# Where the split queries are staged at the start of a gated attention kernel, and the order of its first loads

**Trace summary.** One profiled execution on the slowest core, in us unless ns is written; L12 is line 12 of the kernel. 1 busy time (PEld: TensorE's weight loads), 2 busy tenths in 40 slices (PEclk: granted clock), 3 DMA queues, 4 the chain that ended last, 5 costly groups with the idle time before them and its releaser, 6 DMA issues.

```text
span 1129.8 us, 33888 instructions
## 1 busy us (share of the span) xinstructions
PE 1072.0 (95%) x13294; PEld 875.5 (77%) x13294; DVE 782.3 (69%) x2178; ACT 774.7 (69%) x1389; POOL 650.3 (58%) x635
## 2 busy tenths in 40 slices
PE   4589999999999999999999999999899999899997
PEld 3478999999899998989989989795587787454553
DVE  6557777777777777777777777646566665687777
ACT  5457767677777776767777676545355555898996
POOL 3578888888888888888888887635511110000000
PEclk9989999999999999999999999999999999999999
DMA  8664444444545346345435534149179992232121
GB/s 229 209 187 118 138 144 121 130 148 130 121 134 156 108 130 169 99 130 161 120 116 158 135 103 132 43 151 199 48 172 215 215 200 50 51 66 57 35 67 24
DMA packets 167725, 144.62 MB, mean 128 GB/s; under 512 B 37472, under 2 KB 143376, under 8 KB 167568
## 3 DMA queue, kind: packets, MB, share of 16 engines
q1 hardware_dynamic: 166560, 137.09, 46.4%
q10 hardware_dynamic: 1008, 5.38, 1.5%
HBM read 76.28 MB, written 8.09 MB: 75 GB/s over the span
## 4 chain that ended last, share of the span: by engine, by line
PE 88%; SPq 3%; DVE 3%; issue 2%; POOL 2%; ACT 2%; DMA 1%; ACTq 0%; DVEq 0%
PE ps_t L1788 25%; PE ps_o L1803 15%; PE ps_s L1778 13%; PE ps_s L1079 4%; PE ps_o L1046 4%; PE ps_m L1746 3%; PE ps_s L992 3%; PE ps_t L753 3%; PE ps_t L1020 2%; PE ps_t L1094 2%; PE ps_m L1094 2%; PE ps_o L1094 2%; PE ps_m L1821 2%; SPq L385 1%; PE ps_t L1079 1%
## 5 line engine op out<-in xcount | busy, mean ns | idle before, releaser
L1645 DVE CUSTOM_DVE_ANT_0 sc<-ps_s,bias_sb 128x500 f32<-128x500 f32 x672 | 441.9, 674 | 194.8 <-PE ps_s L1778 190.7
L1521 ACT ACTIVATE ptT<-ps_t 125x512 f32<-125x512 f32 x672 | 380.7, 611 | 199.9 <-PE ps_t L1788 191.8
L1788 PEld LDWEIGHTS ps_t<-id_sb,sc 128*125 128x125 f32 x2688 | 401.6, 189 | 23.5 <-issue 0.6
L1387 POOL TENSOR_SCALAR sc<-sc,negmax 128x1500 f32<-128x1500 f32 x224 | 339.6, 1516 | 121.7 <-DVE negmax L1653 117.7
L1788 PE MATMUL ps_t<-id_sb,sc 128*125 128x128 f32 x2688 | 405.4, 273 | 0.0
L1778 PE MATMUL ps_s<-kst,qbd 120*128 120x500 f16 x672 | 257.8, 384 | 13.8 <-POOL qbd L1370 9.1
L1803 PE MATMUL ps_o<-ptT,vp 125*32 125x112 f32 x6144 | 173.7, 261 | 0.4 <-issue 0.4
L1803 PEld LDWEIGHTS ps_o<-ptT,vp 125*32 125x32 f32 x6144 | 143.2, 110 | 15.8 <-issue 0.8
L1370 POOL TENSOR_TENSOR qbd<-qs,window_sb 120x280 f16<-120x280 f16 x160 | 100.6, 655 | 7.0 <-DMA qs<-q_hl 7.0
L1189 DVE TENSOR_TENSOR kst<-kst 128x448 f16<-128x448 f32 x128 | 78.0, 622 | 35.6 <-ACT kst L1166 35.2
L1778 PEld LDWEIGHTS ps_s<-kst,qbd 120*128 120x128 f16 x672 | 67.3, 100 | 40.2 <-POOL qbd L1370 16.3
(11 more groups left out here) (232 smaller groups left out, 1425.1 us busy)
## 6 DMA issues: line engine op xcount, KB each, us to landing
kst<-kT SPq DMA_DIRECT2D x240, 118.1 KB
kst<-hl SPq DMA_DIRECT2D x240, 118.1 KB
kv<-in_ctx_dram SPq DMA_DIRECT2D x24, 672.0 KB
kvx<-in_ctx_dram SPq DMA_DIRECT2D x12, 672.0 KB
kst<-in_ctx_dram SPq DMA_DIRECT2D x12, 672.0 KB
sc<-w_rows SPq DMA_DIRECT2D x32, 224.0 KB, 3.4
k_kept<-kT SPq DMA_DIRECT2D x8, 756.0 KB, 5.1
ptT<-k_kept SPq DMA_DIRECT2D x8, 756.0 KB, 8.3
```

The lines of the kernel that those rows point to most:

```text
L1387: pool.tensor_scalar(sc[:, s, :], sc[:, s, :], negmax[:, s:s + 1], 1.0, ALU.add, ALU.mult).then_inc(shifted, 1)
L1521: act.activation(turned(t, q), ps_t[0:KP, q, :].rearrange("p (c r) -> p c r", r=P), ACT.Exp).then_inc(probs, 1)
L1645: dve.tensor_tensor_reduce(out=sc[:, s, KT * j:KT * (j + 1)], in0=ps_s[:, j, 0:KT], in1=bias_sb[:, t, KT * j:KT * (j + 1)], scale=SCALE0, ...
L1788: last = pe.transpose(ps_t[0:KP, q, P * c:P * (c + 1)], sc[:, slot(n), KP * cc:KP * (cc + 1)], id_sb[:, :])
```

**Timings so far.**

| what | value |
|---|---|
| median of 3 runs | 1131.61 us (1128.46 to 1136.24) |
| the profiled execution | 1131.65 us, span 1129.8 us |
| busy share of the span | TensorE 95%, VectorE 69%, ScalarE 69%, GpSimd 58% |
| TensorE busy, 28 to 45 us | 7.03 of 17.00 us; DMA share 0.86, 260 GB/s |
| TensorE busy, 45 to 60 us | 8.91 of 15.00 us; DMA share 0.48, granted clock 0.88 |
| TensorE busy, 60 to 80 us | 17.98 of 20.00 us; granted clock 0.83 |
| TensorE busy, 80 to 100 us | 19.96 of 20.00 us; granted clock 1.00 |
| ScalarE L1461, copies into hl | idle before them 15.1 us, 13.9 of it for DMA q_hl<-hl |
| GpSimd L1370, qbd | idle before it 7.0 us, for DMA qs<-q_hl |

**Task.**

```python
# queries: layernorm of x, (32, 56, 128); keys = values = ctx_1024, (32, 1500, 128); 16 heads of 8
logits = jnp.einsum('bhqd,bhkd->bhqk', q, k) + bias          # bias (1, 16, 56, 1500)
weights = jax.nn.softmax(logits * (1.0 / np.sqrt(hd)), axis=-1)
attn = jnp.einsum('bhqk,bhkd->bhqd', weights, v)
x = x + jnp.tanh(g_xattn[0]) * (combined heads @ w_out)
x = x + jnp.tanh(g_ffn[0]) * _L0_ffn_ref(_layernorm(x, axis=-1), ...)     # 8 experts, top 2, gelu
x = x + jnp.tanh(g_xattn[1]) * _L1_xattn_ref(_layernorm(x, axis=-1), ctx_1024, ctx_1024, scale, 0)  # one head
x = x + jnp.tanh(g_ffn[1]) * _L1_ffn_ref(_layernorm(x, axis=-1), ...)     # 8 experts, top 2, relu
```

**Modification.** The high and low halves of the queries are written into parts of ptT (the columns of the last two tiles in chunks 2 to 9) and stored from there. The wait for the stores moves from keys_out(1, 0) to the exponents of tile 5 of the first batch, the first to write there. SyncE issues the context of batch 2 ahead of the third stack group, the last query store ahead of the fourth, the context of batch 3 and the queries of batch 1 ahead of the whole stack of batch 1.

```diff
--- before.py
+++ after.py
@@ -104,7 +104,6 @@
         kT16 = sb("kT16", [P, 2, KC * KE], F16)
         kst = sb("kst", [P, 2, NG * KC * KE], F16)
         hl = sb("hl", [P, 2, T], F16)
-        h16, l16 = hl[:, 0, :], hl[:, 1, :]
         keys_T = [kT16, hl[:, :, :].rearrange("p a n -> p (a n)")[:, 0:2 * KC * KE].rearrange("p (a n) -> p a n", a=2)]
         qs = sb("qs", [P, 2, NG, S], F16)
         qbd = sb("qbd", [P, 2, NG * QW], F16)
@@ -359,6 +358,10 @@
         def group(c):
             return slice(GROUPS[c].start, GROUPS[c].stop)
 
+        def staged(half, c):
+            at = ROWS * (2 + 2 * c + half) + P * (TILES - 2)
+            return ptT[:, at:at + 2 * P].bitcast(F16)[:, 0:P * len(GROUPS[c])]
+
         def group_cols(c):
             return slice(P * GROUPS[c].start, P * GROUPS[c].stop)
 
@@ -1295,7 +1298,7 @@
             def store_queries(c):
                 sp.wait_ge(q_low, c + 1)
                 for half in range(2):
-                    sp.dma_start(q_hl[half, :, group_cols(c)], hl[:, half, group_cols(c)]).then_inc(q_stored[min(c, 1)], 16)
+                    sp.dma_start(q_hl[half, :, group_cols(c)], staged(half, c)).then_inc(q_stored[min(c, 1)], 16)
 
             x_rows = x.rearrange("b s d -> (b s) d").rearrange("(i p) d -> p i d", p=P)
             sp.dma_start(id_sb[:, :], ident).then_inc(ident_in, 16)
@@ -1313,14 +1316,14 @@
             store_queries(1)
             stack_keys(sp, 0, 0, range(0, 2))
             store_queries(2)
-            stack_keys(sp, 0, 0, range(2, NG))
+            load_keys(2, 2)
+            stack_keys(sp, 0, 0, range(2, 3))
             store_queries(3)
-            load_keys(2, 2)
+            stack_keys(sp, 0, 0, range(3, NG))
+            load_keys(3, 3)
             sp.wait_ge(q_stored[1], 32 * (NQ - 1))
-            stack_keys(sp, 1, 1, range(0, 2))
             load_queries(1, 1)
-            load_keys(3, 3)
-            stack_keys(sp, 1, 1, range(2, NG))
+            stack_keys(sp, 1, 1)
 
             def batch(b):
                 if 1 < b < B - RING + 1:
@@ -1478,7 +1481,7 @@
 
             def high_queries(c):
                 act.wait_ge(q_raw, c + 1)
-                act.activation(h16[:, group_cols(c)], turned_q(c), ACT.Copy).then_inc(q_high, 1)
+                act.activation(staged(0, c), turned_q(c), ACT.Copy).then_inc(q_high, 1)
 
             act.wait_ge(eps_set, 1)
             act.activation(r2[:, 0:1], eps_sb[:, 0:1], ACT.Sqrt)
@@ -1516,6 +1519,9 @@
 
                 b, t = n // TILES, n % TILES
                 act.wait_ge(t_raw, TH * n + q + 1)
+                if q == 0 and n == TILES - 2:
+                    act.wait_ge(q_stored[0], 32)
+                    act.wait_ge(q_stored[1], 32 * (NQ - 1))
                 if q == 0 and t in (0, 3) and b > 0:
                     act.wait_ge(first_half if t == 0 else attended, b)
                 act.activation(turned(t, q), ps_t[0:KP, q, :].rearrange("p (c r) -> p c r", r=P), ACT.Exp).then_inc(probs, 1)
@@ -1534,9 +1540,6 @@
                         if q == 0 and t in highs and b + highs[t][0] < B:
                             high(b + highs[t][0], highs[t][1])
                     if b == 0 and t in OUT_FIRST:
-                        if t == 0:
-                            act.wait_ge(q_stored[0], 32)
-                            act.wait_ge(q_stored[1], 32 * (NQ - 1))
                         keys_out(*OUT_FIRST[t])
                     if b == 0 and t < 2:
                         load_bias(act, t + 5)
@@ -1600,7 +1603,7 @@
 
             def low_queries(c):
                 dve.wait_ge(q_high, c + 1)
-                dve.tensor_tensor(l16[:, group_cols(c)], turned_q(c), h16[:, group_cols(c)], ALU.subtract).then_inc(q_low, 1)
+                dve.tensor_tensor(staged(1, c), turned_q(c), staged(0, c), ALU.subtract).then_inc(q_low, 1)
 
             sum_x(0)
             centre_x(0)
```

**Outcome.** The edit hardly moved the run time (+0.36%).

| kernel | median us (lowest to highest, executions) | ratio to before, 95% interval |
|---|---|---|
| before | 1131.74 (1128.46 to 1137.63, 20) | 1 |
| changed | 1137.55 (1130.57 to 1141.65, 20) | 1.0036 [1.0019, 1.0053] |

The change made the kernel slightly slower. The ratio answers to the means of the executions (1136.8 and 1132.6 us, 1.0037) and not to the medians (1.0051). The profiled execution of the changed kernel is its shortest one (1130.57 us, span 1128.7 us), so its trace is read for the order of events, and the medians for the time.

The account below looks back on a forecast made before the run. It took the third stack group's landing, then GpSimd's work, to set the second batch's start: 41.2 + 13.9 = 55.1 us, not 62.02, so 1131.6 - 6.9 = 1124.7; predicted 1124.5 us, 8 in 10 between 1119.0 and 1130.0.

Parts of the forecast that it names:

- The wait of the copy into hl goes: First batch, TensorE: the 9.56 us stop before the key turn at 42.14 goes, the copy into hl starting about 27.
- The third stack group lands at 36 to 38 us: First batch: the third stack group, issued behind two context loads, lands at 36 to 38 us for the next scores.
- The group is the only thing between the old wait and the gain: First batch: after the third stack group lands, GpSimd's fourth shift follows about 4 us later, at about 41, not 47.11.
- GpSimd needs 13.9 us from its fourth shift to the second batch, and moves along unchanged: Start of second batch: 13.9 us of GpSimd's own work behind its fourth shift stays, giving 55.1 us in place of 62.02.
- The strongest way to the other side: First batch: earlier contexts and bias tiles delay third to fifth stack groups by 7 us or more; about 1133 us.
- A shift of the start stays to the end: Behind the second batch's start: TensorE has no long stop, so the 6.9 us gain stays, 1131.6 to 1124.7 us.

**Why the prediction was wrong.**

The forecast was 1124.5 us, 7 us faster, in a range of 1119 to 1130. Measured were 1137.55 us, ratio 1.0036.

**Main cause.** The start of the kernel is bound by transfers, and the change put more of them into its crowded stretch (DMA share 0.86 before and 0.95 after, from 28 to 45 us). The bias tiles 5 and 6 (750 KB each) stand behind the copies into hl in ScalarE's program. With the wait for the query stores gone they left at 28.4 and 33.7 us in place of 41 and 43. Added alone to the kernel before, early bias tiles cost 4.5 us (1136.16 against 1131.68 us). With them late again, and all else as changed, the kernel took 1129.61 us, ratio 0.9984 [0.9963, 1.0004], where the changed one had 1.0036 [1.0019, 1.0053], and 1.0019 [0.9997, 1.0041] when it was measured again. So this side effect turns the change from a draw into a loss; it was in the program text, and the forecast named the tiles only in its worst case and gave them no term in the sum. That the 7 us of gain didn't come is a second matter: in each order of the transfers that was run with the queries in ptT, something that the first batch needs landed late.

Step by step:

- *The wait of the copy into hl goes.* Right: the key turn behind it ran at 32.6 us in place of 42.14.
- *The third stack group lands at 36 to 38 us.* This step failed. The fourth tile's scores, which wait for it, started at 45.38 us, 2.4 us later than before. The issue of batch 2's context took 5.83 us ahead of the group, where 1.53 us had been measured in the old order, and the scores started 7 us after the issue of the group's last copy was done (38.33 to 45.38). With late bias tiles the scores started at 41.77 us; with the context behind the groups, and early tiles, at 37.2. The forecast gave the transfers ahead of the group too little, though the DMA engines were 86% busy there.
- *The group is the only thing between the old wait and the gain.* Wrong too. With the context issued behind the groups the fourth tile did start at 37.2 us, but ScalarE then waited 7.8 us for that context, and the second batch started at 62.1, not at 55. With the queries staged in ptT and the old order of issue it was 38.6 and 64.3 us. In these runs whichever transfer was put last became the wait; in the seven traces beside that of before (62.0 us) the second batch started between 61.2 and 66.2 us. Both orders were run with early bias tiles only. Whether the third group ahead of the context, together with late tiles, brings the forecast gain isn't shown.
- *GpSimd needs 13.9 us from its fourth shift to the second batch, and moves along unchanged.* Right for the changed kernel: 63.41 - 49.51 = 13.90 us. It moved along in the wrong direction, since the shift came 2.4 us later. It isn't a constant where the shift is early: with the context behind the groups it was 20.9 us (41.23 to 62.11), as GpSimd waited for what ScalarE made of that context; with late bias tiles it was 15.3 us, as VectorE waited for tile 5.
- *The strongest way to the other side* (contexts and bias tiles that leave earlier hold the stack groups back) was this mechanism, at 1133 us. The start alone accounts for less than the median: the second batch was 1.4 us late in the shortest execution and 3.8 us in a long one. The rest is the next point.
- *A shift of the start stays to the end.* Only in part right. With early bias tiles alone it did: 4.1 us at the second batch, 4.2 us in the profiled time. In the changed kernel's shortest execution it didn't: 1.4 us late at the second batch, 2.1 us late at 752 us, and 1.1 us short at the end, with a higher granted clock behind 800 us. Over the shorter executions the sizes agree: 9 of 20 had a median of 1132.8 us, 1.2 us above the 15 shorter ones of the kernel before (1131.6). The other 11 took 1136 to 1142 us at a mean clock of 0.986. In one such execution (1140.97 us) 2.4 us of the extra time came from the start, and 6.3 us from between 752 and 957 us, where the kernels don't differ in code and the trace has stretches at half clock (1.2 GHz). The kernel before has such executions too (5 of 20 above 1135.9 us). Why the changed one had more of them is open. Above 1134 us at a clock of 0.986 or less were 5 of 53 further executions of the kernel before, 4 of 10 with SyncE's new order alone, 3 of 7 with early bias tiles alone, 8 of 12 with the queries staged and the old order, 6 of 12 with the context behind the groups, 1 of 10 with late bias tiles, and 3 of 10 of the changed kernel run again (median 1133.56 us).

**What to carry to other kernels.**

Before a wait is taken away, list what stands behind it in the same engine's program, DMA issues above all: they leave earlier too. Here, at a DMA share of 0.86 to 0.95, moving one copy forward handed the wait to another, and two loads issued early cost 4.5 us; so ask what can leave later, and check that it then still lands in time (VectorE waited 3.2 us for a bias tile that left too late). The wait that was taken away here was only the place where the shortage of transfers showed.

**What wasn't expected of the hardware.**

The issue of one pair of context loads took 1.53 us in the kernel before, 1.50 us with SyncE's new order alone, and 5.26 to 7.62 us in the other six traces, for the same bytes. In each of the long ones the last bias tile (750 KB) had been issued at most 7.5 us before; in the short ones that was 8.3 and 11.2 us before. That those tiles are the cause isn't shown. What the sequencer issues later moved with it.

TensorE ran at half clock in a stretch in which the profile counts it busy without a pause (4.00 of 4.00 us, granted clock 0.50, from 764 to 768 us), and only in some executions of the same kernel. The profile models where a matmul ends, and only 16 ran in these 4 us, so short pauses may be hidden. The Trainium skill, "TensorE: Matmul & The Clock Gate", section "What's actually happening", has the clock set by how busy the engine has lately been, with activity releasing the throttle. The changed kernel's trace bears that out behind the 7.00 us wait of TensorE at 63.4 us (granted clock 0.77 from 60 to 80 us, 1.00 from 80 to 100 us); for the stretch from 764 us on the longer execution shows no pause before it, with the reserve just made. Half clock while TensorE waited cost little here: with early bias tiles alone the clock was 0.50 from 28 to 45 us, and the profiled time rose by 4.2 us, the delay of the second batch being 4.1.
